# Attention weightings two at a time, with a third buffer of weights, in a fused transformer and expert kernel

**Trace summary.** The page is one execution under the profiler, slowest core; times in us unless marked ns, Lnnn a source line. Parts: engine busy times, 40 slices in busy tenths (PEclk is TensorE's granted clock), DMA queues, the critical chain, the costliest instruction groups (busy, mean ns, idle before and its releaser), DMA issues.

```text
span 900.2 us, 16193 instructions
## 1 busy us (share of the span) xinstructions
PE 869.8 (97%) x5668; PEld 555.2 (62%) x5668; DVE 473.1 (53%) x1381; ACT 338.9 (38%) x643; POOL 288.5 (32%) x403
## 2 busy tenths in 40 slices
PE   8987999999999999999999999999999999999994
PEld 4534356456556546636645655759989876767663
DVE  5456256446435535634745733634676555656552
ACT  1342423422532532442343253242333545555440
POOL 3403012241151141241233215125455444444332
PEclk9999999999999999999999999999999999999998
DMA  6500100020020020011003012313647777776820
GB/s 236 176 1 23 48 1 1 25 71 1 24 71 1 20 76 1 1 48 48 0 26 118 1 48 73 141 38 117 208 147 241 258 263 246 238 277 212 295 93 12
DMA packets 37685, 88.34 MB, mean 98 GB/s; under 512 B 13411, under 2 KB 26596, under 8 KB 30310
## 3 DMA queue, kind: packets, MB, share of 16 engines
q1 hardware_dynamic: 32118, 75.40, 24.6%
q0 software_dynamic: 5056, 11.37, 4.0%
q10 hardware_dynamic: 432, 0.54, 0.2%
HBM read 76.33 MB, written 11.49 MB: 98 GB/s over the span
## 4 chain that ended last, share of the span: by engine, by line
PE 87%; DVE 7%; issue 2%; ACT 1%; POOL 1%; DMA 1%; another core or an unknown queue 0%; DVEq 0%; POOLq 0%
PE ps L514 13%; PE ps L520 12%; PE ps L463 10%; PE ps L607 9%; PE ps L625 9%; PE ps L484 8%; PE ps L672 5%; PE ps L647 4%; PE ps L438 3%; PE ps L391 3%; PE ps L399 3%; PE ps L334 2%; DVE st_ln L801 1%; DVE arena L861 1%; PE ps L657 1%
## 5 line engine op out<-in xcount | busy, mean ns | idle before, releaser
L913 DVE SCALAR_TENSOR_TENSOR arena<-ps,arena 128x1024 f32<-128x1024 f32 (+1 forms) x80 | 80.9, 1011 | 180.5 <-PE ps L463 180.3
L1389 ACT ACTIVATE arena<-ps 128x1024 f32<-128x1024 f32 (+1 forms) x80 | 95.6, 1195 | 203.0 <-DVE arena L913 201.8
L520 PE MATMUL ps<-ff2T,hT 128*128 128x256 f32 x512 | 121.9, 385 | 0.2 <-ACT hT L1375 0.2
L514 PE MATMUL ps<-xT,ff1T 128*128 128x512 f32 x256 | 118.8, 604 | 0.1
L520 PEld LDWEIGHTS ps<-ff2T,hT 128*128 128x128 f32 x512 | 93.7, 190 | 29.6 <-issue 18.1
L625 PE MATMUL ps<-w_sb,arena 128*128 x400 | 95.8, 383 | 0.0
L484 PE MATMUL ps<-arena 128*32 128x384 f32 (+3 forms) x1024 | 85.6, 441 | 1.4 <-ACT arena L1389 1.4
L463 PE MATMUL ps<-arena 32*128 32x512 f32 (+3 forms) x896 | 80.2, 460 | 6.6 <-ACT arena L1389 6.1
L625 PEld LDWEIGHTS ps<-w_sb,arena 128*128 128x128 f32 x400 | 72.2, 190 | 17.4 <-issue 9.5
L514 PEld LDWEIGHTS ps<-xT,ff1T 128*128 128x128 f32 x256 | 45.6, 190 | 59.8 <-issue 59.1
L1440 ACT ACTIVATE arena<-ps,arena 128x128 f32<-128x128 f32 (+1 forms) x94 | 34.4, 430 | 98.2 <-PE ps L593 87.6
(11 more groups left out here) (195 smaller groups left out, 1430.7 us busy)
## 6 DMA issues: line engine op xcount, KB each, us to landing
arena<-in_w SPq DMA_DIRECT2D x24, 1024.0 KB
hT<-in_w SPq DMA_DIRECT2D x14, 1024.0 KB
wts<-in_w SPq DMA_DIRECT2D x9, 1024.0 KB
w_sb<-in_w SPq DMA_DIRECT2D x8, 1024.0 KB, 4.8
token_store<-x SPq DMA_DIRECT2D x8, 520.0 KB, 3.5
arena<-in_x SPq DMA_DIRECT2D x8, 512.0 KB, 3.7
arena<-in_epack SPq DMA_DIRECT2D x25, 134.0 KB
slot_table<-padid POOLq DMA_DIRECT2D x4, 576.0 KB
```

The costliest lines, as they stand in the source:

```text
L514: last = eng.matmul(ps[:, 6 + m % 2, :], ff1T[:, kd, m * P:(m + 1) * P], xT3[:, kd, :], start=kd == 0, stop=kd == KD - 1)
L520: last = eng.matmul(quarter(6, t), hT[:, m, t * P:(t + 1) * P], ff2T[:, m, :], start=m == 0, stop=m == FM - 1)
L913: eng.scalar_tensor_tensor(out=o, in0=i, scalar=0.0, in1=m, op0=ALU.max, op1=ALU.mult).then_inc(s_sd, 1)
L1389: eng.activation(o, i, ACT.Relu).then_inc(s_sa, 1)
```

**Timings so far.**

- median of 3 runs: 900.43 us (900.43 to 901.43)
- profiled execution: 901.94 us, span 900.2 us
- TensorE matmul busy: 869.8 us (97%)
- VectorE busy: 473.1 us (53%)
- ScalarE busy: 338.9 us (38%)
- GpSimd busy: 288.5 us (32%)
- TensorE's share of the chain that ended last: 87%
- scores (L463): 80.2 us busy, 896 instructions, 6.6 us idle before them
- weightings (L484): 85.6 us busy, 1024 instructions, 1.4 us idle before them
- granted clock of TensorE, mean: 0.994

**Computes.**

```python
# x: [8, 512, 256] f32; H = 256, 16 heads of D = 16, FF = 1024, 8 experts
h  = layernorm(x, g1, b1) @ (sf_w * mask).T + sf_b
x1 = x + h
a  = layernorm(x1, g2, b2)
q, k, v = heads(a @ wq.T + bq), heads(a @ wk.T + bk), heads(a @ wv.T + bv)
w  = relu(q @ k.T / sqrt(D)) * causal          # not a softmax
ctx = (w / (sum(w) + 1e-9)) @ v
x2 = x1 + ctx @ wo.T + bo
r  = x2 + relu(layernorm(x2, g3, b3) @ ff1.T + ff1_b) @ ff2.T + ff2_b
y  = layernorm(x + r)
# experts: token -> argmax(y @ centroids.T), alpha = sigmoid(best affinity)
e  = y + relu(layernorm(y, ln_g[e], ln_b[e]) @ w1[e].T + b1[e]) @ w2[e].T + b2[e]
out = layernorm(y + alpha * e + (1 - alpha) * y)
```

**Modification.** Weightings 1 and 2, 3 and 4, 5 and 6, 7 and 8 are issued in pairs behind scores 3, 5, 7 and 9; 0 and 9 stay alone. That needs a third buffer of weights: in the first batch the first half of the hidden layer (`hT`), later the rows of `xh` and `xT`, which are made one tensor. Waits are set for its other users. Units are dealt out again, one to the steps that hold a pair and two to most others; the two heads computed ahead in the first batch move from steps 5 and 6 to 6 and 8; the third turn of the sums moves from step 8 to 9; in the last step the ff2 unit is split around the two transposes of the next x. GpSimd's first sum of the second residual waits for the third norm of batch one.

```diff
-UNITS = ((0,), (1, 2), (3, 4), (5,), (6, 7), (8, 9), (10, 11), (12,), (13,), (14,))
+UNITS = ((0,), (1, 2), (3, 4), (5,), (6, 7), (8,), (9, 10), (11,), (12, 13), (14,))
...
-        xh = sb("xh", [P, NT, H])
-        xT = sb("xT", [P, KD, S])
+        xhT = sb("xhT", [P, NT * H + KD * S])
+        xh = xhT[:, 0:NT * H].rearrange("p (t h) -> p t h", t=NT)
+        xT = xhT[:, NT * H:].rearrange("p (k s) -> p k s", k=KD)
...
+        def weights(b, n):
+            if n % 3 < 2:
+                return att[:, n % 3, :, :]
+            return xhT[:, :].rearrange("p (f s) -> p f s", f=4) if b else hT[:, 0:4, :]
+
+        def wait_weights(eng, b, n):
+            if n >= 3:
+                eng.wait_ge(s_av, STEPS * b + n - 2)
+            elif b:
+                eng.wait_ge(s_av, STEPS * b)
+            if n == 2 and b == 0:
+                eng.wait_ge(s_pad, 16)
+            if n == 2 and b:
+                eng.wait_ge(s_T["ln3"], 2 * b)
+                eng.wait_ge(s_v, 2 * b + 2)
+                eng.wait_ge(s_k, 2 * b + 2)
+                if b > 1:
+                    eng.wait_ge(s_af, b - 1)
...
-            if n == 5:
+            if n == 6:
                 eng.wait_ge(s_Te["ln2"], 2)
                 eng.wait_ge(s_Td["ln2"], 2)
                 pe_ahead_head(eng, wqT, 0, 6, s_q)
-            if n == 6:
+            if n == 8:
                 pe_ahead_head(eng, wkT, 0, 7, s_k)
...
-                if n:
+                if n == 1:
+                    pe_weigh(eng, b, 0)
+                elif n % 2:
+                    pe_weigh(eng, b, n - 2)
                     pe_weigh(eng, b, n - 1)
...
                 if n == STEPS - 1 and more:
+                    pe_ffn2_part(eng, f, NT - 1, (0, 1))
                     pe_x_T(eng, b + 1, 0, 4)
-                if n == STEPS - 1 and not more:
+                    pe_ffn2_part(eng, f, NT - 1, (2, 3))
+                    pe_x_T(eng, b + 1, 1, 4)
+                    continue
+                if n == STEPS - 1:
...
-                if n == STEPS - 1 and more:
-                    pe_x_T(eng, b + 1, 1, 4)
...
-            if STEPS * b + n >= 2:
-                eng.wait_ge(s_av, STEPS * b + n - 1)
+            wait_weights(eng, b, n)
...
-                if n == 8:
+                if n == 9:
                     dve_turn_out(eng, b, 2)
...
+            if b >= 2:
+                eng.wait_ge(s_av, STEPS * b - 1)
...
-                eng.wait_ge(s_f2, 2 * b) if b else eng.wait_ge(s_pad, 16)
+                eng.wait_ge(s_f2, 2 * b) if b else eng.wait_ge(s_av, STEPS)
...
-                if b == 0 and n == 5:
+                if b == 0 and n == 6:
                     act_queries(eng, 1, (0,), (6, 6))
-                if b == 0 and n == 6:
+                if b == 0 and n == 8:
                     act_keys(eng, 1, (0,), (7, 5))
...
             if b:
                 eng.wait_ge(s_xh["ln4"], b)
+            else:
+                eng.wait_ge(s_xh["ln3"], 1)
             eng.tensor_tensor(r2[:, :, :], xkf[:, :, :], x2[:, :, :], ALU.add).then_inc(s_r2, 1)
```

More of the change, by code:

```diff
@@ L467, in pe_weigh @@
         def pe_weigh(eng, b, n):
-            gt, pieces, buf = n // 5, PIECES[n % 5], n % 2
+            gt, pieces, src = n // 5, PIECES[n % 5], weights(b, n)
             if n == 0 and b == 1:
@@ L484, in pe_weigh @@
                     last = eng.matmul(ps[32 * s:32 * s + 32, 4 + gp, kt * P:S], vA[:, kt, head, :],
-                                      att[:, buf, s, c:c + S - kt * P], start=(gp, kt) in FIRST, stop=(gp, kt) in LAST,
+                                      src[:, s, c:c + S - kt * P], start=(gp, kt) in FIRST, stop=(gp, kt) in LAST,
                                       skip_group_check=True)
@@ L901, in dve_scores @@
         def dve_scores(eng, b, n):
-            pieces, buf = PIECES[n % 5], n % 2
+            pieces, dst = PIECES[n % 5], weights(b, n)
             eng.wait_ge(s_s, STEPS * b + n + 1)
-            if STEPS * b + n >= 2:
-                eng.wait_ge(s_av, STEPS * b + n - 1)
+            wait_weights(eng, b, n)
             if n % 5 == 2:
-                o = att[:, buf, :, :].rearrange("p s (c q) -> p (s c) q", c=2)[:, :, 0:P]
+                o = dst.rearrange("p s (c q) -> p (s c) q", c=2)[:, :, 0:P]
                 i = ps[:, 0:4, :].rearrange("p s (c q) -> p (s c) q", c=2)[:, :, 0:P]
             else:
-                o, i = att[:, buf, :, 0:len(pieces) * P], ps[:, 0:4, 0:len(pieces) * P]
+                o, i = dst[:, :, 0:len(pieces) * P], ps[:, 0:4, 0:len(pieces) * P]
             m = tri2[:, 0:i.shape[2]].unsqueeze(1).broadcast_to([P, i.shape[1], i.shape[2]])
@@ L1378, in act_scores @@
         def act_scores(eng, b, n):
-            pieces, buf = PIECES[n % 5], n % 2
+            pieces, dst = PIECES[n % 5], weights(b, n)
             eng.wait_ge(s_sd, STEPS * b + n + 1)
-            if STEPS * b + n >= 2:
-                eng.wait_ge(s_av, STEPS * b + n - 1)
+            wait_weights(eng, b, n)
             if n % 5 == 2:
-                o = att[:, buf, :, :].rearrange("p s (c q) -> p (s c) q", c=2)[:, :, P:2 * P]
+                o = dst.rearrange("p s (c q) -> p (s c) q", c=2)[:, :, P:2 * P]
                 i = ps[:, 0:4, :].rearrange("p s (c q) -> p (s c) q", c=2)[:, :, P:2 * P]
             else:
-                o, i = att[:, buf, :, len(pieces) * P:S], ps[:, 0:4, len(pieces) * P:S]
+                o, i = dst[:, :, len(pieces) * P:S], ps[:, 0:4, len(pieces) * P:S]
             eng.activation(o, i, ACT.Relu).then_inc(s_sa, 1)
```

**Forecast.** TensorE was taken to bound the kernel where the change acts, from the second batch on, so its switch costs count. The sum was 900.4 - 4.2 + 0.9 - 0.1 = 897.0 us, range 895.2 to 898.8 us.

**Outcome.** The edit saved 0.74% of the run time.

The changed kernel takes 894.66 us (median of 5 runs, 893.12 to 895.72) against 900.43 us: a ratio of 0.9926, 95% interval 0.991 to 0.9942.

The account below looks back on a forecast made before the run.

Parts of the forecast that it names:

- 4.2 us gained by pairing: TensorE, seven batches: four weightings per batch stand directly behind another, each saving a 0.15 us switch, 4.2 us in all.
- 0.9 lost in the first batch: First batch, no units: sums' first two turns start 0.86 us later, dragging the context chain over VectorE's next eviction; 0.9 us charged.
- 0.1 gained from GpSimd's later residual add: Start of batch two: GpSimd's later residual may remove a few tenths of contention; counted as 0.1 us gained.
- TensorE has no idle time between attention steps from the second batch on: From batch two, the previous batch's feed-forward units fill score eviction time, so TensorE bounds the kernel; only its switch costs count.
- the other outcome that was named: Paired weightings keep 1.01 us and VectorE's later turns cost 0.5 us in six batches: about 903 us; chance of slower 0.06.
- The forecast of no new wait in the last step: Last step: no new wait expected, though the transpose of the next x waits for the later turn of the sums.
- no step behind the first batch would get a new wait: Redealt units leave every step about 3.7 us of other work behind its scores, more than 2.4 us of eviction.

**Why the prediction was too slow, point by point.**

**The main cause is GpSimd's new wait, and it was charged as a trifle.** The forecast was 897.0 us: 4.2 us gained by pairing (28 times 0.15 us, four pairs in each of seven batches), 0.9 lost in the first batch, and 0.1 gained from GpSimd's later residual add. With that wait alone put into the kernel before, the time was 894.63 us against 901.08 (ratio 0.9932), as much as the whole change brings; with everything but that wait it was 900.46 us (ratio 0.9997). In the kernel before, GpSimd starts the first of two adds in SBUF, of 2.35 us each, just before VectorE starts the four instructions of the third norm at the start of batch two (81.68 and 81.82 us). The four then last 5.43 us instead of 1.38 us, and TensorE waits 4.19 us for them; its mean granted clock is then 0.71 from 87.0 to 88.8 us and 0.63 from 88.8 to 92.0 us, where it had been 1.00 up to 87.0. The idle time costs 4.1 us and the slower groups behind it 1.6 us. The wait puts the adds behind the norm, and nothing waits for them there: from batch two's first scores to its first ff1 unit it takes 8.0 us instead of 13.6, 5.6 us less. The mechanism (contention between VectorE and GpSimd) was named; its size was put at 0.1 us where it measured 5.6. The step that failed is the sentence that TensorE has no idle time between attention steps from the second batch on: that was read off the fifth batch, and the longest single wait of TensorE in the whole trace lies at the second batch's start, where the change acts too. The other terms, taken together, came out close to nothing where a gain of 3.3 us was forecast, so without the wait the forecast would have been too fast.

The Trainium skill, "SBUF — State Buffer", section "Who interferes with whom", says that VectorE in a two-port mode (a `tensor_scalar` can be in one) and GpSimd hold a shared pair of ports as a lock for a whole instruction, and that the second to come is fully blocked. The trace agrees: in the kernel before, the first two of the four instructions lasted 2.36 and 2.50 us and ended 0.15 us after the first and the second add, the other two lasted 0.40 us each; without the adds beside them each of the four lasts 0.41 us. GpSimd's adds had the same length either way. Which mode the instructions ran in, the trace doesn't show.

**Pairing saves what was said per switch, but less per batch.** Two weightings one behind the other take 1.86 us instead of 2.00, 0.14 us a pair; 0.15 was forecast, so the other outcome that was named, that a weighting behind a weighting keeps its full price, is wrong. (The time given for that outcome, about 903 us, is not what its own terms add up to: 900.4 + 0.9 - 0.1 + 6 x 0.5 = 904.2 us.) But a batch was to be 0.60 us shorter and is 0.39 (72.55 to 72.16 us from one batch's values to the next's). In the fifth batch the ten weightings take 9.43 us instead of 10.00, 0.57 less. Splitting the ff2 unit around the two transposes takes 0.15 of it back: 2.75 us for the three before, 2.90 now. That cost had no term in the forecast. With the unit left whole, the three took 2.72 us, but the weighting ahead of them then cost 0.27 us more, as the transpose waited for the later turn of the sums, and a batch took 72.24 us. The forecast of no new wait in the last step holds only thanks to the split.

**One batch of the seven loses.** The forecast said that no step behind the first batch would get a new wait. In the seventh batch TensorE now waits 0.85 us ahead of scores 9. Timelines of the changed kernel: TensorE's row, then VectorE's.

```profile
488.54 1.15 PE L487 MATMUL ps<-arena 32*128 32x128 f32 x16 [0.85 <-ACT xhT L1420]
...
483.00 0.69 DVE L991 TENSOR_TENSOR r<-ps,r 128x512 f32<-128x512 f32 x1 [2.53 <-PE ps L544]
...
486.31 0.69 DVE L942 SCALAR_TENSOR_TENSOR xhT<-ps,arena 128x512 f32<-128x512 f32 x1
```

VectorE's add of the first ff2 half needs unit 11, which is now in step 7 and not in step 6; the add waits 2.53 us for it, and the counting of the expert tiles, which this batch alone has behind it, then pushes the eviction of scores 8 to 486.31, though those scores were complete at about 484. The batch takes 73.14 us; it was 72.62. This cause is read from the timelines; no run changed the order of these steps alone.

**The first batch loses 2.1 us and not 0.9.** It has no units, so pairing gives it little and puts VectorE's turns of the sums later. From the starts of its scores, before and after: scores 3 to 4 went from 3.43 to 4.50 us, 4 to 5 from 3.56 to 4.37, 5 to 6 from 3.98 to 3.43 (the head moved away), 6 to 7 from 3.99 to 4.72; the sum is 2.06 us. The two steps of 0.8 and 0.7 us are those that VectorE's later turns hold up, and with the 0.55 us gained they are the 0.9 or so that was charged. What the forecast missed is the first, 1.07 us: with no weighting in step 2, TensorE idles 2.40 us there, not 1.40, and though scores 3 start no later for that, the granted clock behind them is 0.50 for 2 us, the level of 1.2 GHz; the scores take 2.01 us instead of 1.07 and the next weighting 1.52 instead of the 0.89 of such a weighting at 1.00. Scores 3 are complete 0.9 us later, and so is their eviction, for which scores 4 wait. With the first batch alone put back in its old order, the changed kernel took 892.66 us, 2.0 us less than 894.66, and the granted clock stayed at 1.00.

**The account.** From rows: -5.6 (GpSimd's wait), +2.1 (first batch), -2.5 (six batches, 0.39 to 0.49 us each), +0.5 (the seventh) make -5.5 us, and that is what the two traces show from the first scores to the start of the experts: 582.75 us before, 577.24 after. The medians say -5.8, and the interval of the ratio is -5.2 to -8.1 us. Without the wait the terms are +0.1 us, which fits the kernel that had everything but the wait. The two profiled spans differ by 7.2 us. Of that, 0.3 lie ahead of the first scores (33.76 and 33.42), and 1.35 among the experts, behind the change: 616.51 to 900.2 before, 610.66 to 893.0 after. The four kernels of the experiments have 282.3 to 282.5 us there too, with the old order or the new, so that part is of the one execution profiled before and none of the change's.

**What to carry to other kernels.**

Read the longest waits of the bounding engine over the whole span before summing gains in the steady state: one wait of 4.19 us where two batches meet, with the slower groups behind it, cost 5.6 us, more than the 28 saved switches were to give (4.2 us). Where VectorE's norm is on the critical path, look for GpSimd instructions on SBUF in the same microseconds, and hold those back if nothing waits for them. A reordering that pays where other work fills the gaps is to be left out of the stages that have no such work, and the batches that carry extra work of VectorE are to be looked at one by one.

**What the runs showed of the hardware.**

Behind scores, a weighting in tiles of 128 x 32 costs 0.89 us ahead of another weighting and 1.00 us ahead of a 128 x 128 group; the second of a pair costs 0.97 us. New operands, or another tensor behind them, don't bring the price back: the first of a pair costs 0.89 or 0.88 us whichever of the two reads the third buffer. The weight load of the next group, 190 ns for 128 x 128 and 109 ns for 128 x 32, is another possible reason for the 0.11 us. Scores speak against it, as they cost 1.07 or 1.08 us ahead of either, but no run separates the two. The Trainium skill, "TensorEngine Tiling (Array Packing)", section "Key Properties", says that a change of the tiling mode drains the engine. The trace fits that, with 0.11 us between the two costs.

Two VectorE instructions that read PSUM were not lengthened by GpSimd's adds. In the changed kernel, the eviction at 87.22 us took 1.23 us beside the add at 87.50, as it does elsewhere, and the copy of the transposes at 86.11 us, which started in the middle of the add at 85.07, took 0.81 us, as in all eight batches. Two of the norm's four instructions, from SBUF to SBUF, were lengthened. The granted clock by stretches, first of the kernel before at the start of batch two, then of the changed kernel in the first batch (columns: stretch, TensorE busy, weight loads, VectorE, ScalarE, GpSimd, granted clock, DMA share, GB/s):

```profile
87.00:88.80 1.80, 1.50 (x8) 1.17 (x8) 0.25 (x1) 0.74 (x1) 1.42 (x1) 0.71 0.30 92
88.80:92.00 3.20, 3.20 (x26) 1.18 (x25) 1.85 (x2) 0.04 (x1) 0.94 (x1) 0.63 0.60 156
```

```profile
44.40:46.40 2.00, 2.00 (x8) 0.51 (x8) 0.70 (x4) 0.00 (x0) 0.89 (x2) 0.50 0.00 0
46.40:48.00 1.60, 1.60 (x24) 0.86 (x24) 0.69 (x1) 0.72 (x1) 0.00 (x0) 0.58 0.00 0
48.00:50.00 2.00, 2.00 (x36) 0.83 (x28) 0.95 (x3) 0.73 (x1) 0.00 (x0) 1.00 0.00 0
```

A wait of 2.40 us was thus dearer than its length, by 0.9 us on the scores and 0.6 us on the weighting behind it; waits of 1.53 and 1.66 us later in the same batch had scores of the usual 1.14 and 1.15 us behind them.
